# Graph attention on one core: the rows of 19 chunks are fetched by SyncE, row by row, instead of by GpSimd's gathers

### What is the reference?

```python
def _gat(x, src, dst, W, att_src, att_dst, bias, n):
    xw = (x @ W).reshape(n, H, D)
    a_src = jnp.einsum('nhc,hc->nh', xw, att_src)
    a_dst = jnp.einsum('nhc,hc->nh', xw, att_dst)
    logits = jax.nn.leaky_relu(a_src[src] + a_dst[dst], NEG_SLOPE)
    m = jax.ops.segment_max(logits, dst, num_segments=n)
    ex = jnp.exp(logits - m[dst])
    s = jax.ops.segment_sum(ex, dst, num_segments=n)
    alpha = ex / (s[dst] + EPS)
    msg = xw[src] * alpha[..., None]
    out = jax.ops.segment_sum(msg, dst, num_segments=n)
    return out.mean(axis=1) + bias
...
h = _gat(x, src, dst, W1, ...) + (x @ lW1 + lb1);  h = relu(h)
out = _gat(h, src, dst, W2, ...) + (h @ lW2 + lb2)
...
x = _layernorm(x + layer0(x));  x = _layernorm(x + layer1(x))   # layer1: 64-channel edge attention
```

### What does the change do?

In passes 0 and 1 the gathers of unit 123 (12 chunks) and of the first 7 chunks of unit 124 are left out on GpSimd. In each of the 19 turns of the loop SyncE fetches one of these 19 chunks: it loads the chunk's 128 node numbers to one partition, takes them from there into registers in 12 groups of 10 or 11, and issues one transfer of 288 bytes for each row, into a buffer of the third pass that is unused until then. ScalarE and TensorE read those chunks from that buffer. Three semaphores are merged with others, to make room for new ones.

```diff
+    SIDE, SIDES = NU - 8, (NU - RING) // RING - 1
+    assert G < SIDES < 2 * G
...
+        side_src = sb_over_x("side_src", [1, P], I32)
...
+        side_rows = prob3[0][:, :, :].rearrange("p c d -> p (c d)")[:, 0:SIDES * HALF].rearrange("p (c w) -> p c w", w=HALF)
+
+        def beside(c):
+
+            if not c.at_least(SIDE) or c.at_least(SIDE + 2):
+                return 0
+            return SIDES - G if c.at_least(SIDE + 1) else G
...
+            def fetch_side_src(k, half):
+                h = P // 2
+                sp.dma_start(side_src[0:1, h * half:h * half + h],
+                             src[bass.ds(UE * SIDE + P * k + h * half, h)].rearrange("(p e) -> p e", p=1))\
+                    .then_inc(side_src_in, 16)
+
+            def fetch_side_rows(p, c, part):
+
+                k, done = c.q - 1, (2 * SIDES + 1) * p
+                r0, r1 = [P * (2 * c.s + part + i) // (2 * RING) for i in range(2)]
+                if part == 0 and c.s == 0:
+                    sp.wait_ge(side_src_in, 16 * (2 * c.q - 1 + done))
+                    fetch_side_src(k, 1)
+                if part == 0 and c.s == RING // 2:
+                    sp.wait_ge(side_src_in, 16 * (2 * c.q + done))
+                    fetch_side_src(k + 1, 0)
+                _, nodes = nc.values_load_multi_w_load_instructions(side_src[0:1, r0:r1], engines=(mybir.EngineType.SP,))
+                for r, node in zip(range(r0, r1), nodes):
+                    sp.dma_start(side_rows[r:r + 1, bass.ds(k, 1), :].rearrange("p a w -> p (a w)"),
+                                 tab[p][bass.ds(node, 1), HALF:2 * HALF]).then_inc(side_in[p], 16)
...
                 for c in units(sp):
                     n = NU * p + c.u
+                    aside = p < 2 and not isinstance(c.q, int)
...
                         fetch_cuts(p, c.plus(3))
+                    if aside:
+                        fetch_side_rows(p, c, 0)
...
                     if not c.below(1):
                         store(p, c.plus(-1))
                         if not c.at_least(NU - RING + 1):
                             fetch_own(p, c.plus(RING - 1))
+                    if aside:
+                        fetch_side_rows(p, c, 1)
...
-                    for j in range(chunks(c)):
+                    for j in range(beside(c) if p < 2 else 0, chunks(c)):
                         nc.gpsimd.indirect_dma_start(...)
```

More of the change, by code:

```diff
@@ L115, in landed, with came_aside @@
         return 16 * each * c.q + 16 * (before + (tail if c.at_least(NU - 1) else each))
+    def came_aside(p, c, count):
+        return sum(count(m) for before in range(2) for u, m in ((SIDE, G), (SIDE + 1, SIDES - G))
+                   if u % RING == c.s and (before < p or before == p and c.at_least(u)))
     def first_landed(p, c):
-        return landed(p, c, 1, 1, 2, 2)
+        return landed(p, c, 1, 1, 2, 2) - 16 * came_aside(p, c, lambda m: 1)
     def rest_landed(p, c):
-        return landed(p, c, G - 1, LASTC - 1, G - 2, LASTC - 2)
+        return landed(p, c, G - 1, LASTC - 1, G - 2, LASTC - 2) - 16 * came_aside(p, c, lambda m: m - 1)
     def chunks(c):
@@ L249, in build @@
         row_out = [sb_over_x(f"row_out{k}", [W, D]) for k in range(2)]
-        sb_over_x("rest_of_x", [P, 1520])
+        side_src = sb_over_x("side_src", [1, P], I32)
+        sb_over_x("rest_of_x", [P, 1520 - P])
         rows = sb_over_x("rows", [P, RING * G * 2 * D])
@@ L374, in build @@
         src0_in = sem("src0_in")
-        end_in = sem("end_in")
         src_in = sem("src_in")
@@ L406, in build @@
         rel_kept = sem("rel_kept")
-        end_ready = sem("end_ready")
         test_step = sem("test_step")
-        outside_ready = sem("outside_ready")
         outside_summed = sem("outside_summed")
@@ L413, in build @@
         idx_staged = sem("idx_staged")
+        side_in = [sem(f"side_in{p}") for p in range(2)]
+        side_src_in = sem("side_src_in")
         first_in = [sem(f"first_in{s}") for s in range(RING)]
@@ L508, in build, with chunk_rows @@
         rows_of = (rows_g, rows_g, rows_e)
+        side_rows = prob3[0][:, :, :].rearrange("p c d -> p (c d)")[:, 0:SIDES * HALF].rearrange("p (c w) -> p c w", w=HALF)
[3 more added lines that the diff above has]
+            return SIDES - G if c.at_least(SIDE + 1) else G
+        def chunk_rows(c, j):
+            if j < beside(c):
+                return side_rows[:, G * (c.u - SIDE) + j, :]
+            return rows_g[:, G * c.s + j, :]
         raw_space = x_tab[0:D, XPART - 8:XPART, :].rearrange("p b c -> p (b c)")
@@ L1010, in _ @@
                 fetch_cuts(p, unit(2))
+                if p > 0:
+                    sp.wait_ge(side_src_in, 16 * p * (2 * SIDES + 1))
+                if p < 2:
+                    fetch_side_src(0, 0)
                 for c in units(sp):
                     n = NU * p + c.u
+                    aside = p < 2 and not isinstance(c.q, int)
                     if p == 1:
@@ L1028, in _ @@
                         copy_dst()
-                        sp.dma_start(end_i[:, :], bass.AP(dst.tensor, (FULL - 1) * UE, [[0, P], [UE, 2]])).then_inc(end_in, 16)
+                        sp.dma_start(end_i[:, :], bass.AP(dst.tensor, (FULL - 1) * UE, [[0, P], [UE, 2]])).then_inc(dst_copied, 16)
                     if not c.below(1):
@@ L1036, in _ @@
                     sp.wait_ge(row_stored, 32 * NU * (p + 1))
-            sp.wait_ge(dst_copied, 48)
+            sp.wait_ge(dst_copied, 64)
             sp.wait_ge(row_stored, 32 * (NU * 3 - 2))
@@ L1080, in _ @@
                             .then_inc(first_in[c.s] if j < (2 if p == 2 else 1) else rows_in[c.s], 16)
-            pool.wait_ge(end_ready, 1)
+            pool.wait_ge(prep_step, 65)
             for k, u in enumerate((FULL - 1, FULL)):
@@ L1291, in _ @@
                                     accum_out=outside[0:1, 7:8]).then_inc(test_step, 1)
-            dve.wait_ge(test_step, 25)
-            dve.sem_inc(outside_ready, 1)
             dve.wait_ge(rel_kept, 5)
@@ L1491, in _ @@
                 if p == 0:
-                    dve.wait_ge(end_in, 16)
+                    dve.wait_ge(dst_copied, 64)
                     nc.vector.tensor_copy(end_f[:, :], end_i[:, :]).then_inc(prep_step, 1)
                     dve.wait_ge(prep_step, 64)
-                    nc.vector.tensor_scalar(end_at[:, :], end_f[:, :], row_no[:, 0:1], None, ALU.add).then_inc(end_ready, 1)
+                    nc.vector.tensor_scalar(end_at[:, :], end_f[:, :], row_no[:, 0:1], None, ALU.add).then_inc(prep_step, 1)
                 a, b, c, d = [unit(u) for u in range(TAIL, NU)]
@@ L1692, in strip_of @@
             def strip_of(p, c):
[L1694 to L1697, removed]
+                n, at, m = NU * p + c.u, G * c.s, chunks(c)
+                heads_of = slice(D + 1, GW)
+                if beside(c.plus(1)) > beside(c):
+                    act.wait_ge(side_in[p], 16 * P * SIDES)
+                if beside(c) < m:
+                    act.wait_ge(rows_in[c.s], rest_landed(p, c))
+                if beside(c) == 0:
+                    act.wait_ge(first_in[c.s], first_landed(p, c))
                 if not (p == 0 and c.below(1)):
@@ L1700, in strip_of @@
                 if not c.below(1):
-                    before = G * c.plus(-1).s + G - 1
-                    nc.scalar.activation(strip[:, 0, :], a_src[:, before, :], ACT.Copy).then_inc(strip_ready, 1)
+                    nc.scalar.activation(strip[:, 0, :], chunk_rows(c.plus(-1), G - 1)[:, heads_of], ACT.Copy)\
+                        .then_inc(strip_ready, 1)
                 else:
                     act.sem_inc(strip_ready, 1)
-                m = chunks(c)
-                nc.scalar.activation(strip[:, 1:m + 1, :], a_src[:, at:at + m, :], ACT.Copy).then_inc(strip_ready, 1)
+                b = beside(c)
+                if b > 0:
+                    first = G * (c.u - SIDE)
+                    copied = nc.scalar.activation(strip[:, 1:b + 1, :], side_rows[:, first:first + b, heads_of], ACT.Copy)
+                if b < m:
+                    copied = nc.scalar.activation(strip[:, b + 1:m + 1, :], rows_g[:, at + b:at + m, heads_of], ACT.Copy)
+                copied.then_inc(strip_ready, 1)
                 if not c.at_least(NU - 1):
-                    act.wait_ge(first_in[c.plus(1).s], first_landed(p, c.plus(1)))
-                    nc.scalar.activation(strip[:, G + 1, :], a_src[:, G * c.plus(1).s, :], ACT.Copy)\
+                    if beside(c.plus(1)) == 0:
+                        act.wait_ge(first_in[c.plus(1).s], first_landed(p, c.plus(1)))
+                    nc.scalar.activation(strip[:, G + 1, :], chunk_rows(c.plus(1), 0)[:, heads_of], ACT.Copy)\
                         .then_inc(strip_ready, 1)
@@ L2037, in _ @@
             pe.wait_ge(x_kept, NXG + 2)
-            pe.wait_ge(outside_ready, 1)
+            pe.wait_ge(test_step, 25)
```

(5 more changed lines are left out.)

### What does the profiler show before the change?

One profiled execution on the slowest core, in us unless ns is written; L12 is line 12 of the kernel. 1 busy time (PEld: TensorE's weight loads), 2 busy tenths in 40 slices (PEclk: granted clock), 3 DMA queues, 4 the chain that ended last, 5 costly groups with the idle time before them and its releaser, 6 DMA issues. The chain is left out here.

```text
span 7227.3 us, 87026 instructions
## 1 busy us (share of the span) xinstructions
PE 3954.1 (55%) x21983; PEld 3690.3 (51%) x21983; DVE 3733.0 (52%) x9512; ACT 2922.0 (40%) x5694; POOL 4436.6 (61%) x4701
## 2 busy tenths in 40 slices
PE   4454445545444355555555555555666666666666
PEld 4444444444444344444444444445666666666666
DVE  4333333333333444444444444445777777777777
ACT  2222222222222144444444444444555555555555
POOL 4666666666666556666666666646666666666663
PEclk7556555555555555555655555555555555555555
DMA  5322222222222222222222222222222222222221
GB/s 117 65 53 52 52 52 52 52 54 53 52 53 53 42 53 57 56 55 55 55 55 55 55 55 55 55 57 67 75 75 76 75 75 75 76 75 75 75 75 47
DMA packets 354021, 444.78 MB, mean 62 GB/s; under 512 B 142024, under 2 KB 233574, under 8 KB 353360
## 3 DMA queue, kind: packets, MB, share of 16 engines
q0 software_dynamic: 150112, 217.86, 16.9%
q10 hardware_dynamic: 50400, 132.89, 5.4%
q1 hardware_dynamic: 153424, 93.06, 5.1%
HBM read 407.90 MB, written 39.55 MB: 62 GB/s over the span
## 5 line engine op out<-in xcount | busy, mean ns | idle before, releaser
L1077 POOL DMA_INDIRECT rows<-tab,idx_now x4653 | 4398.3, 945 | 2701.6 <-issue 1613.8
L1384 DVE TENSOR_SCALAR share_prev<-psum,prev_all 128x4 f32<-128x4 f32 x258 | 57.1, 221 | 2219.6 <-remote 2212.7
L2087 PE MATMUL psum<-share,rows 128*65 128x132 f32 (+10 forms) x6240 | 1178.2, 380 | 0.1
L2183 PE MATMUL psum<-own,hot_t 112*128 112x64 f32 x3126 | 697.8, 421 | 848.0 <-DVE mix L1550 745.7
L2183 PEld LDWEIGHTS psum<-own,hot_t 112*128 112x128 f32 x3126 | 675.7, 330 | 874.8 <-issue 635.6
L2087 PEld LDWEIGHTS psum<-share,rows 128*65 128x65 f32 x6240 | 1091.9, 222 | 6.9 <-DVE share L1394 0.2
L1754 ACT ACTIVATE sums<-psum 65x448 f32<-65x448 f32 x260 | 140.3, 540 | 2029.5 <-remote 2011.8
L2114 PE MATMUL psum<-w_next,turned 65*112 65x72 f32 x262 | 83.5, 421 | 1101.1 <-ACT turned L1758 1100.9
L2199 PE MATMUL psum<-hot,prob 128*128 128x112 f32 x3126 | 668.3, 407 | 31.5 <-issue 31.5
L2199 PEld LDWEIGHTS psum<-hot,prob 128*128 128x128 f32 x3126 | 648.4, 318 | 31.1 <-issue 31.0
L2114 PEld LDWEIGHTS psum<-w_next,turned 65*112 65x112 f32 x262 | 58.0, 281 | 1115.3 <-ACT turned L1758 943.5
(11 more groups left out here) (246 smaller groups left out, 6525.7 us busy)
## 6 DMA issues: line engine op xcount, KB each, us to landing
rel_t<-rel_row ACTq DMA_DIRECT2D x256, 336.0 KB
rows<-tab,idx_now POOLq DMA_INDIRECT x4653
rel_t<-rel_runs ACTq DMA_DIRECT2D x128, 336.0 KB
own<-tab SPq DMA_DIRECT2D x262, 63.0 KB
cut<-cut_row SPq DMA_DIRECT2D x130, 120.2 KB
tab<-row SPq DMA_DIRECT2D x131, 112.0 KB
tab<-row SPq DMA_DIRECT2D x131, 63.0 KB
own<-tab SPq DMA_DIRECT2D x131, 56.0 KB
```

The costliest lines, as they stand in the source:

```text
L1077: nc.gpsimd.indirect_dma_start(rows_of[p][:, G * c.s + j, 0:D] if raw else rows_of[p][:, G * c.s + j, :], None, x if raw else halves[p], b ...
L2087: done = nc.tensor.matmul(summed[:, :, LO[j]:HI[j]], rows_g[:, at + j, 0:D + 1], of[:, j, :, 0:SUBS[j]], start=not opened, stop=j == chunk ...
L2183: done = nc.tensor.matmul(added3[:, j, :], hot_t[k][:, P * j:P * j + P], own3[c.s][:, 0:D], start=True, stop=True)
```

### What were the times without the change?

| | |
|---|---|
| time, median of 3 runs | 7234.48 us (7227.44 to 7234.76) |
| profiled execution, its own time | 7229.1 us |
| its span | 7227.3 us |
| PE / PEld busy | 3954.1 us (55%) / 3690.3 us (51%) |
| DVE busy | 3733.0 us (52%) |
| ACT busy | 2922.0 us (40%) |
| POOL busy | 4436.6 us (61%), of it 4398.3 us in the gathers |
| granted TensorE clock, mean | 0.586 |

### What was expected?

GpSimd's gathers bound the kernel before, SyncE's row transfers and loads after: 114 x (8.3 + 6.7) = 1,710 us over its room, less 53 us gained, gives about 8890 us; forecast 8850 us, range 7175 to 10400 us.

### Did it help?

| | before | after |
|---|---|---|
| time, median | 7230.52 us (7225.99 to 7234.76, 8 runs) | 11752.32 us (11743.31 to 11759.9, 8 runs) |
| span of the profiled execution | 7227.3 us | 11745.4 us |
| POOL busy | 4436.6 us | 4400.0 us |
| packets of queue q1 (SyncE's among them) | 153,424 | 270,316 |

What follows compares the result with a forecast made beforehand.

Steps and rivals of the forecast that it cites:

- The bound before the change: First two passes: GpSimd's gathers, one every 1.25 us, set the pace at 17.9 us a unit; SyncE has 4.4 to 6 us of room.
- That SyncE would become the pace: Loops of both passes: SyncE's new work, 12.7 us a unit, exceeds its room by 6.7 us (first) and 8.3 us (second).
- The price of a row: Units 6 to 119 of a pass: each single-row transfer takes SyncE an estimated 0.5 us, with 21.3 rows a unit.
- The price of a load, 1 us: Units 6 to 119 of a pass: each of two loads of node numbers into registers takes SyncE 1 us.
- The old work of SyncE: SyncE's existing work in a 17.9 us unit, leaving room of 6 us in the first pass and 4.4 us in the second.
- The 53 us of gain: GpSimd, two passes: 19 skipped gathers save 23.8 us, unit 123's turn about 2.9 us; twice that is some 53 us.
- The range: Whole kernel: between 7175 and 10400 us around the forecast of 8850 us; slower given 0.64.
- the sum's own upper bound of 29 us of rows a unit: SyncE in the loops: 21.3 rows a unit cost at most 29 us, from 1.35 us per fetch with a loaded address.
- The way to a faster kernel: SyncE in the loops: rows under 0.2 us each fit into its waits, giving 7182 us; faster had chance 0.33.

### Why was the prediction wrong, though it had the right side?

**The main cause.** The change asks SyncE for 21.3 single-row transfers and two loads of node numbers in each unit of two loops, and SyncE had 4 to 6 us of room in the 17.9 us of a unit. A row cost it at least 0.98 us (0.750 us of it the issue) and 1.08 us in the mean, so the rows alone took 21 to 23 us, and a unit grew from 17.9 us to 36.8 and 38.4 us: 4490 of the 4522 us. With the row transfers and their loads left out and everything else of the change in place, the kernel took 7261.08 us, against 7283.29 us for the kernel before on the same chip.

**The bound before the change: right.** GpSimd's gathers, one every 1.25 us, set the pace, and SyncE had little room. The prediction took 6 us of it in the first pass; in that pass SyncE's waits for new rows are 6.2 us each (655.2 us in 106).

**That SyncE would become the pace: right.** The prediction counted its work against its waits. After the change GpSimd waited 22.5 us before a unit's gathers, VectorE 17.2 us for the cut that SyncE issues, and SyncE for nothing.

**The price of a row: this step failed.** The prediction estimated 0.5 us a row, between a transfer with a fixed address (0.30 us) and the six fetches of own rows (1.35 us each). It was 0.98 us where nothing disturbed SyncE. That term alone is 21.3 x 0.48 = 10.2 us a unit, 2330 us in 228 units. The transfer that was taken as the lower bound was a store of 64 two-byte numbers to a fixed address, not a fetch of 72 four-byte numbers from an address in a register. A row of 72 elements at an address from a register goes as 12 pieces of 6, and its issue took 0.750 us; the same row made 73 elements long goes as one piece, took 0.237 us, and the kernel then took 9607.61 us. The Trainium skill, "DMA: Bandwidth & Descriptors", section "Why a DMA increments its semaphore by 16 and not by 1", says that a transfer is spread over the largest number of engines up to 16 that divides both sides' slowest dimension (one of size 1 left aside), and that software may split one contiguous run so that it spreads. The packets agree: against the kernel before (153,424 on q1) there are 116,892 more with 12 pieces, 24.0 a row, 155,804 more with 16 pieces (rows made 80 elements long), 32.0 a row, and 9,884 more with one, 2.0 a row, so two packets for each piece.

**The price of a load, 1 us: also too small.** With 10 of 12 gathers left out, so that little disturbs SyncE, a load of 11 numbers took 2.49 us and one of 10 numbers 1.2 us, 4.2 us a unit, so 2.2 us were missing.

**The old work of SyncE, 12 us a unit in the first pass and 13.5 us in the second: about right, but not for the reason given.** Taking 20.9 us of rows and 4.2 us of loads from the measured units leaves 11.7 and 13.3 us for it. Most of that is not work of its own. With 10 of 12 gathers of a unit left out, a unit of the first pass fell from 36.8 to 29.7 us at the same median issue time for a row, which leaves 4.6 us: 7.1 us of a unit are SyncE's instructions, some of them those of rows, taking longer while the gathers are under way. The prediction had read such stretched time as a fixed length. The misses add up: 10.2 us for the rows and 2.2 us for the loads, less 0.2 us of old work, are 12.2 us, and the units were forecast at 24.6 and 26.2 us and took 36.8 and 38.4 us.

**The 53 us of gain: off by more than half.** With the row transfers and their loads left out the gain was 22 us. GpSimd ran into the end of its ring after the skipped unit and waited 12.9 us in the first pass and 12.3 us in the second for TensorE's sums, where it had waited 3.2 us; in the first pass 5.5 us more went at its end, where GpSimd waits for the last stored rows (48.9 us, before 43.4 us).

**The range.** Its upper end of 10400 us was set below the sum's own upper bound of 29 us of rows a unit, which by the same sum gives some 13,060 us. It lies some 1350 us under the result.

**The way to a faster kernel** was put at under 0.2 us a row. Rows at 0.2 us, 4.3 us, and the prediction's own 2 us of loads are 6.3 us a unit, more than the 4.4 and 6 us of room that it had found, so by its own prices the work didn't quite fit there.

### What carries over to other kernels?

Before moving work to an engine that issues transfers, price one instruction of exactly the new kind (length, address from a register or fixed, number of pieces) and multiply it by the count in one turn of the loop; then hold it against that engine's room in a turn, not in the span. An engine without busy time in the profile isn't idle: look at the distance from its last issue to the release that it waits for. What a producer gains by skipping work is only kept as far as its ring of buffers lets it run ahead.

### What did the runs show of the hardware?

SyncE's issue of one contiguous row from HBM took 0.237 us in one piece (73 elements), 0.529 us in 16 pieces (80 elements) and 0.750 us in 12 pieces (72 elements); the last two differ against their number of pieces, and the cause of that wasn't found. A load of 11 numbers into registers took SyncE 2.49 us and one of 10 numbers 1.2 us; no run tells why.

SyncE's instructions slow down while GpSimd's gathers run: 11 rows of 73 elements took 13.78 us in that time and 4.85 us outside of it, and 4.86 us in the same place once most gathers were gone. The slow time comes later than the gathers: after the change the rows kept their pace until 2041.9 us, 4 us behind a unit's first gather at 2037.74 us, and had regained it at 2018.6 us, 3.3 us behind the end of the last. In the kernel before, the old transfers look the same. In the second pass's loop of that kernel the register moves of the rel_runs copy took about 0.7 us; with 10 of 12 gathers left out the same moves took 0.03 us:

```profile
L1015 SPq MOVE rel_runs<-rel_row x218: 4/697/727, 2647.6 to 4584.0; - x109
...
L1069 SPq MOVE rel_runs<-rel_row x228: 29/29/42, 3911.4 to 7436.6; - x114
```

By what the gathers slow SyncE (descriptors, memory, instruction supply) no run here tells. The number of packets on the instruction queue q14 doesn't go with it: 50 in the kernel before, which shows the slow moves, and 271 in the kernel with rows of 73 elements and 10 of 12 gathers left out, whose rows kept 0.46 us each.
